# Four-layer graph network: later layers' weights loaded after layer 1, rows of the adjacency asked for two tiles ahead, and the heads' grid points spread by DMA

## What was changed

Weights and biases that only layers 3 and 4 need are taken out of the loads among layer 1's blocks. They are loaded after layer 1's last product, and the small steps that use them follow layer 2's norm on VectorE, with three small products on TensorE. The natural rows are asked for two tiles ahead, and VectorE makes a tile's scaled features before its minimum and diagonal. The grid points `MN` of all heads are turned by one matmul into 78 rows, copied, written to a DRAM tensor and read back, each head's row repeated over 128 partitions, by the queue that also loads the ring; the matmuls that spread them and the copies behind these are gone.

```diff
-        MN = sb("MN", [P, TILES, HEADS], BF16)
+        MN = sb("MN", [P, HEADS, TILES], BF16)
+        points = pieces[:].rearrange("p a q -> p (a q)")[0:Q78, 0:P]
...
-            k = [(dst, d[name]) for dst, name in ((W0[:], "W0"), (W1[:], "W1"), (W1T, "W1T"), (a1, "a12"), (W2[:], "W2"),
-                                                   (gW[:], "gW"), (gWT, "gWT"), (ga, "ga"), (gru[:], "gru"))]
-            k += [(b0[:], d["b0"].to_broadcast([P, F])), (b2_two[:, 0], d["b2"][0:1].to_broadcast([P, F])),
-                  (b2_two[:, 1], d["b2"][1:2].to_broadcast([P, F]))]
+            early = [(dst, d[name]) for dst, name in ((W0[:], "W0"), (W1[:], "W1"), (W1T, "W1T"), (a1, "a12"))]
+            early += [(b0[:], d["b0"].to_broadcast([P, F]))]
+            late = [(dst, d[name]) for dst, name in ((W2[:], "W2"), (gW[:], "gW"), (gWT, "gWT"), (ga, "ga"), (gru[:], "gru"))]
+            late += [(b2_two[:, 0], d["b2"][0:1].to_broadcast([P, F])), (b2_two[:, 1], d["b2"][1:2].to_broadcast([P, F]))]
             for e in range(2):
-                k += [(gb[:, e, 1:4].rearrange("p a f -> p (a f)"), d["gbi"][e:e + 1].to_broadcast([P, G3])),
-                      (stage[:, e], d["gbh"][e:e + 1, F:].to_broadcast([P, 2 * F])),
-                      (gb[:, e, 0], d["gbh"][e:e + 1, 0:F].to_broadcast([P, F]))]
-            assert 16 * len(k) == W_ALL
+                late += [(gb[:, e, 1:4].rearrange("p a f -> p (a f)"), d["gbi"][e:e + 1].to_broadcast([P, G3])),
+                         (stage[:, e], d["gbh"][e:e + 1, F:].to_broadcast([P, 2 * F])),
+                         (gb[:, e, 0], d["gbh"][e:e + 1, 0:F].to_broadcast([P, F]))]
+            assert 16 * len(early) == W_EARLY and 16 * len(late) == W_LATE
             def nat_load(t):
                 if t >= 4:
...
             nat_load(0)
             sp.dma_start(x[:], d["x"]).then_inc(x_in, 16)
             nat_load(1)
-            nat_load(2)
             for t in range(TILES):
-                for dst, src in k[WEIGHTS_A_TILE * t:WEIGHTS_A_TILE * (t + 1)]:
+                for dst, src in early[WEIGHTS_A_TILE * t:WEIGHTS_A_TILE * (t + 1)]:
                     sp.dma_start(dst, src).then_inc(weights_in, 16)
                 for b, (o_, w) in enumerate(BLOCKS):
                     n = t * NB + b
                     sp.wait_ge(ring_free, n + 1)
                     ge(sp, pos_done, n + 1 - CHUNKS)
                     sp.dma_start(ring[:, n % CHUNKS, 0:w], d["adjB"][b, t, :, 0:w]).then_inc(ring_in[n % CHUNKS], 16)
-                if t + 3 < TILES:
-                    nat_load(t + 3)
+                if t + 2 < TILES:
+                    nat_load(t + 2)
+            sp.wait_ge(z_done, 2 + GROUPS)
+            for dst, src in late:
+                sp.dma_start(dst, src).then_inc(late_in, 16)
...
+                if b == SUMS + 2 and t == SPREAD_AT:
+                    sp.wait_ge(points_out, 1)
+                    sp.dma_start(points_kept.rearrange("k (t p) -> (k t) p", p=P), points).then_inc(points_written, 16)
+                    sp.wait_ge(points_written, 16)
+                    for k in range(HEADS):
+                        sp.dma_start(tops[k], points_kept[k:k + 1].to_broadcast([P, NP])).then_inc(points_in[k], 16)
...
-            def point_copy(k, b, bank):
-                o_, w = BLOCKS[b]
-                act.wait_ge(mb_done, k * NB + b + 1)
-                A_(tops[k][:, o_:o_ + w], ps[:, bank, 0:w], ACT.Copy).then_inc(mb_out, 1)
             for b in range(2, NB - 1):
                 edge_cell(2 * b - 2)
                 edge_cell(2 * b - 1)
-                for q in POINTS0[b]:
-                    point_copy(0, q, 2 + q % 2)
+                if b == SUMS + 1:
+                    act.wait_ge(points_turned, 1)
+                    A_(points, ps[0:Q78, 2, 0:P], ACT.Copy).then_inc(points_out, 1)
...
             def weight_products():
-                pe.wait_ge(weights_in, W_ALL)
+                pe.wait_ge(weights_in, W_EARLY)
                 mm(ps[:, 7, 0:2], lhsT=W1T, rhs=a1, start=True, stop=True)
-                for k in range(HEADS):
-                    mm(ps[:, 7, 2 + 2 * k:4 + 2 * k], lhsT=gWT[:, k], rhs=ga[:, k], start=True, stop=True)
                 mm(ps[:, 7, P:2 * P], lhsT=lone[:].to_broadcast([P, P]), rhs=W1[:], start=True, stop=True).then_inc(wprod, 1)
...
+            pe.wait_ge(late_in, W_LATE)
+            for k in range(HEADS):
+                last = mm(ps[:, 6, 2 * k:2 * k + 2], lhsT=gWT[:, k], rhs=ga[:, k], start=True, stop=True)
+            last.then_inc(late_prod, 1)
...
-                def spread_points(k, b, bank, before):
-                    if k == 0:
-                        pe.wait_ge(win_done, NB)
-                    ge(pe, mb_out, before)
-                    for tt, t in enumerate(tiles_of(b)):
-                        last = mm(ps[:, bank, tt * P:(tt + 1) * P], lhsT=MN[:, t, k:k + 1].to_broadcast([P, P]), rhs=ident16,
-                                  start=True, stop=True)
-                    last.then_inc(mb_done, 1)
+                def turn_points():
+                    pe.wait_ge(win_done, NB)
+                    mm(ps[0:Q78, 2, 0:P], lhsT=MN[:].rearrange("p k t -> p (k t)"), rhs=ident16, start=True,
+                       stop=True).then_inc(points_turned, 1)
                 def gates_and_points(b):
                     between = {4: lambda: edge_gates(2 * b - 2), 14: lambda: edge_gates(2 * b - 1)}
-                    for k, q in enumerate(POINTS0[b]):
-                        between[18 + 2 * k] = lambda q=q: spread_points(0, q, 2 + q % 2, q - 1)
+                    if b == SUMS + 1:
+                        between[18] = turn_points
                     return between
...
                                 head_product(k - 1, t - 1, 7)
-                            if t + 4 in POINTS and k + 1 < HEADS:
-                                if k:
-                                    pe.wait_ge(zh_out, k * NB)
-                                b = POINTS.index(t + 4)
-                                spread_points(k + 1, b, 7, (k + 1) * NB + b)
...
+            def late_steps():
+                ve.wait_ge(late_prod, 1)
+                step(v.tensor_copy(v6[:], ps[:, 6, 0:2 * HEADS].rearrange("p (k a) -> p a k", a=2)))
+                check(steps[0], V6_READY)
+                step(v.tensor_tensor(b2[:], b2_two[:, 0], b2_two[:, 1], ALU.add))
+                check(steps[0], B2_READY)
+                step(v.tensor_tensor(gb[:, :, 1:3].rearrange("p e a f -> p e (a f)"),
+                                     gb[:, :, 1:3].rearrange("p e a f -> p e (a f)"), stage, ALU.add))
+                split_bias()
...
             def scan(t):
-                ve.wait_ge(summed, t + 1)
-                ge(ve, diag_done, t)
-                v.tensor_reduce(mn[:, t:t + 1], nat[t % 4], AX.X, ALU.min)
-                v.tensor_tensor(hb[:, 0], nat[t % 4][:, t * P:(t + 1) * P], ident[:], ALU.mult).then_inc(nat_used, 1)
                 ve.wait_ge(sd_done, t + 1)
                 v.reciprocal(D[:, t:t + 1], sd[:, t:t + 1]).then_inc(D_done, 1)
                 ve.wait_ge(D_done, t + 1)
                 if t >= 4:
                     ve.wait_ge(ring_free, CHUNKS + (t - 3) * NB)
                 v.tensor_scalar(scaled[:, t % 4], x[:, t], D[:, t:t + 1], None, ALU.mult).then_inc(xs_done, 1)
+                ve.wait_ge(summed, t + 1)
+                ge(ve, diag_done, t)
+                v.tensor_reduce(mn[:, t:t + 1], nat[t % 4], AX.X, ALU.min)
+                v.tensor_tensor(hb[:, 0], nat[t % 4][:, t * P:(t + 1) * P], ident[:], ALU.mult).then_inc(nat_used, 1)
                 ve.wait_ge(nat_used, t + 1)
                 v.tensor_reduce(dg[:, t:t + 1], hb[:, 0], AX.X, ALU.add).then_inc(diag_done, 1)
...
                     if t == 0:
-                        ve.wait_ge(mb_out, (k + 1) * NB)
+                        ve.wait_ge(points_in[k], 16)
```

More of the change, by code:

```diff
@@ L170, in program @@
         V_kept = nc.dram_tensor("V_kept", [P, NP], F32, kind="Internal").ap()
+        points_kept = nc.dram_tensor("points_kept", [HEADS, NP], BF16, kind="Internal").ap()
         weights_in = sem("weights_in")
@@ L178, in program @@
         gl_row = sem("gl_row")
+        late_in = sem("late_in")
         consts = sem("consts")
         wprod = sem("wprod")
+        late_prod = sem("late_prod")
         nat_in = [sem(f"nat_in{k}") for k in range(4)]
@@ L272, in program @@
         win_done = sem("win_done")
-        mb_done = sem("mb_done")
-        mb_out = sem("mb_out")
+        points_turned = sem("points_turned")
+        points_out = sem("points_out")
+        points_written = sem("points_written")
+        points_in = [sem(f"points_in{k}") for k in range(HEADS)]
         row_in = [sem(f"row_in{s}") for s in range(3)]
@@ L332, in program @@
         CONSTS = 6 + 2 * WINDOWS
-        W_ALL = 16 * 18
+        W_EARLY, W_LATE = 16 * 5, 16 * 13
         R2 = NB * TILES
@@ L353, in program @@
         SUMS = 3
-        POINTS0 = {b: [] for b in range(NB)}
```

(36 more changed lines are left out.)

## The computation

```python
def reference(x, adj, ...):
    x = _layernorm(x + relu(D * (adj + I) * D @ (x @ W) + b))           # layer 1, D = 1/sqrt(row sums of adj + I)
    x = _layernorm(x + relu(softmax(where(adj > 0, leaky(f1 + f2.T), -9e15)) @ (x @ W)))   # layer 2
    x = _layernorm(x + concat([(adj > 0) @ x, (adj < 0) @ x]) @ Wn + bn * diag(adj)
                     + (adj @ x) @ We + be * diag(adj))                 # layer 3
    # layer 4: adj without its diagonal; a GRU cell on adj @ x, and the mean of 3 attention heads into a second GRU cell
    heads = mean(softmax(where(adj > 0, e_plus[None], where(adj < 0, e_minus[None], -9e15))) * adj @ (x @ Wk) for k in range(3))
    x = _layernorm(x + diag(adj) * gru_edge(adj @ x, x) + diag(adj) * gru_node(heads, x))
    return x
```

## Baseline

| | |
|---|---|
| measured | 1486.07 us, median of 3 (1486.05 to 1487.77) |
| the profiled execution | 1483.14 us, span 1481.3 us |
| busy share of the span | TensorE matmul 91%, VectorE 62%, ScalarE 37%, GpSimd 16% |
| chain that ended last | PE 79%, DMA 11%, DVE 5%, ACT 2% |
| in it, by line | heads' matmul L1257 29%, ring loads 11%, L1100 10%, L1065 10%, L1012 9%, L1059 5%, L941 3% |
| DMA | 318.76 MB, mean 215 GB/s |

### One profiled run, no edit

The page is one execution under the profiler, slowest core; times in us unless marked ns, Lnnn a source line. Parts: engine busy times, 40 slices in busy tenths (PEclk is TensorE's granted clock), DMA queues, the critical chain, the costliest instruction groups (busy, mean ns, idle before and its releaser), DMA issues.

```text
span 1481.3 us, 12149 instructions
## 1 busy us (share of the span) xinstructions
PE 1355.2 (91%) x4299; PEld 680.8 (46%) x4299; DVE 922.8 (62%) x1333; ACT 547.0 (37%) x479; POOL 231.4 (16%) x235
## 2 busy tenths in 40 slices
PE   3687878799988999998999999999999999999994
PEld 1333334344443444455655455644445444544551
DVE  5788988888864000003116263599878987898565
ACT  4334433767740000000111001456564556455323
POOL 0000002660020000000000000134321322123111
PEclk9899998799998999999899999999999999999997
DMA  9999993000025767647457338688876888688201
GB/s 382 399 402 403 406 402 116 1 0 0 0 87 164 192 193 195 195 148 224 156 173 231 124 101 298 209 321 321 298 279 248 326 298 295 234 321 317 99 0 48
DMA packets 99947, 318.76 MB, mean 215 GB/s; under 512 B 11041, under 2 KB 26272, under 8 KB 86304
## 3 DMA queue, kind: packets, MB, share of 16 engines
q1 hardware_dynamic: 99872, 317.83, 61.1%
HBM read 314.38 MB, written 3.41 MB: 215 GB/s over the span
## 4 chain that ended last, share of the span: by engine, by line
PE 79%; DMA 11%; DVE 5%; ACT 2%; SPq 2%; issue 1%; POOL 0%; ACTq 0%; DVEq 0%
PE ps L1257 29%; DMA ring<-in_adjB 11%; PE ps L1100 10%; PE ps L1065 10%; PE ps L1012 9%; PE ps L1059 5%; PE ps L941 3%; PE ps L1162 2%; PE ps L1282 1%; PE ps L1239 1%; PE ps L1081 1%; PE ps L1283 1%; SPq L447 1%; PE ps L1042 1%; PE ps L1082 1%; PE ps L1121 1%
## 5 line engine op out<-in xcount | busy, mean ns | idle before, releaser
L1257 PE MATMUL ps<-arena,x 128*128 128x512 f32 (+1 forms) x1092 | 442.0, 563 | 2.9 <-ACT shared L840 1.6
L1257 PEld LDWEIGHTS ps<-arena,x 128*128 128x128 f32 x1092 | 204.9, 190 | 230.9 <-issue 225.2
L833 ACT ACTIVATE arena<-arena,bench 128x3328 f32<-128x3328 bf16 x78 | 239.9, 3077 | 190.9 <-PE ps L1257 178.6
L941 PE MATMUL ps<-ring,bench 128*128 128x512 f32 (+1 forms) x364 | 172.6, 620 | 54.9 <-DMA ring<-in_adjB 54.9
L1893 DVE TENSOR_TENSOR arena<-arena,ring 128x3328 f32<-128x3328 f32 x51 | 185.6, 3639 | 27.4 <-ACT arena L833 25.3
L1065 PE MATMUL ps<-ring,x 128*128 128x512 f32 (+1 forms) x364 | 175.7, 564 | 0.0
L1100 PE MATMUL ps<-ring,x 128*128 128x512 f32 (+1 forms) x364 | 157.4, 586 | 3.8 <-DVE x L1428 3.8
L941 PEld LDWEIGHTS ps<-ring,bench 128*128 128x128 f32 x364 | 71.6, 208 | 133.5 <-issue 100.9
L1614 DVE SCALAR_TENSOR_TENSOR bench<-b,cols,ps 128x128 f32<-128x128 f32 x26 | 7.3, 343 | 200.4 <-PE ps L1042 200.4
L614 POOL TENSOR_TENSOR ring<-ring,nid 128x128 f32<-128x128 f32 x51 | 90.1, 1767 | 221.2 <-DMA ring<-in_adjR 221.2
L1059 PE MATMUL ps<-arena,shared 128*128 128x512 fp8e4 (+1 forms) x364 | 103.4, 366 | 8.9 <-DVE shared L1441 8.9
(11 more groups left out here) (287 smaller groups left out, 1490.9 us busy)
## 6 DMA issues: line engine op xcount, KB each, us to landing
ring<-in_adjB SPq DMA_DIRECT2D x468, 256.0 KB, 3.6
ring<-in_adjR SPq DMA_DIRECT2D x51, 1664.0 KB, 8.2
arena<-in_adjR SPq DMA_DIRECT2D x27, 1664.0 KB, 8.5
shared<-in_adj SPq DMA_DIRECT2D x7, 1664.0 KB, 14.5
es<-in_adj SPq DMA_DIRECT2D x7, 1664.0 KB, 14.3
xT<-in_adj SPq DMA_DIRECT2D x6, 1664.0 KB, 14.3
ring<-in_adjB SPq DMA_DIRECT2D x78, 128.0 KB, 2.5
y<-in_adj SPq DMA_DIRECT2D x6, 1664.0 KB, 14.5
```

What stands on the lines that cost most here:

```text
L833: A_(E[n % 3], below[n % 3], ACT.Exp, bias=tt_[:, t * HEADS + k:t * HEADS + k + 1], scale=-WIN).then_inc(e_exp, 1)
L941: mm(ps[:, b, 0:w], lhsT=scaled[:, t % 4], rhs=ring[:, n % CHUNKS, 0:w], start=(t == 0), stop=(t == TILES - 1)).then_inc(ring_free, 1)
L1257: last = mm(ps[:, b, 0:w], lhsT=x[:, t], rhs=E[n % 3][:, o_:o_ + w], start=(t == 0), stop=(t == TILES - 1))
```

## On the chip

About level: a run takes 0.31% less time than it did.

The kernel with the change took 1481.69 us (median of 9 runs, 1477.81 to 1482.74), against 1486.73 us before (median of 9, 1486.05 to 1487.98): ratio 0.9969, 95% interval 0.9959 to 0.9980. It is faster by some 5 us where 12.5 to 13 were forecast. The profiled execution took 1480.52 us, span 1478.8 us. The profiled execution of before (1483.14 us) lies under all its timed runs above, so a difference of these two traces shows only 2.5 us of the 5; the traces are used here to see where time went, the timed runs for how much.

What follows compares the result with a forecast made beforehand. Layer 1 was taken as bound by its loads, at its end by TensorE; layer 4 by TensorE. Sum: 6 (layer 1) + 7.5 (matmuls) - 1 (ring stall) = 12.5 us, so 1473.5 us, range 1468 to 1480.

Steps and rivals of the forecast that it cites:

- the part on layer 1: Layer 1: fewer loaded weights and natural rows asked for one tile later were counted as a gain of 6 us.
- The stall at the ring: Layer 4: new loads behind a write that is waited for hold up the ring; 1 us of stall allowed.
- the 6.3 us of the new reads: Layer 4: the new loads, 2.56 MB, were put at 6.3 us at 404 GB/s.
- the some 14 us of products: Layer 4: the ring's 13 chunks were said to cover some 14 us of products while the new loads run.
- The matmuls taken away: Layer 4: spreading matmuls of 7.8 us, a third before the heads, two thirds in them; gain counted as 7.5 us.
- the weights that leave: Layer 1's loads: 2.30 MB of weights leave, which at 404 GB/s is 5.7 us.
- the rows' order: Layer 1's end: with rows asked for one tile later only two tiles run back to back, worth up to 1.8 us.
- VectorE did not give it back: Layer 1's end: VectorE's last minimum, 3.61 us, starts later and may give back the up to 1.8 us.
- the feared stall of the ring in each tile: Layer 1: minimum waits for later rows, each of 26 tiles loses 0.8 us, making 1494 us; chance of slower 0.06.
- The late weights' own cost: Layer 2: late weights land where nothing loads, their small steps fall into VectorE's idle time behind the norm; counted as nothing.

## Afterwards

### Why the prediction was wrong in size

The direction was right. The main cause of the outcome, 5 us faster and not 12.5: the part on layer 1 saves about what was forecast, but in layer 4 one small write that the loading queue waits for empties the ring of blocks and costs 7 us, which eats all that the removed matmuls bring. With the wait for that write moved 12 ring blocks on, and nothing else changed, the kernel took 1475.87 us, ratio 0.9937 to before, against 0.9969 for the change as made, and in its trace the stretch from the general product's fifth block to the heads fell from 83.1 to 76.0 us.

1. **The stall at the ring, allowed with 1 us: the step that failed.** The forecast expected the detour of the grid points over DRAM to hold up the ring, set the 6.3 us of the new reads against the some 14 us of products that the ring's chunks cover, and gave the write ahead of the reads no duration. The cover was right: from the write's issue at 890.11 us TensorE needed 14.4 us to reach the missing block. The hold-up was 19.0 us: 9.21 for the write, about 7 of them with some 2.7 MB of earlier loads still being moved and about 2 with the DMA engines nearly idle; 1.35 for issuing the reads; 8.39 for the reads and the next block. The difference is the 4.63 us that TensorE stood idle. After it the clock was at the low level (0.50), and the next 7 products took 8.3 us where they take 6.0 at full clock (10 in 8.6 us with the wait 12 blocks later): another 2.3 us. Both went when the queue loaded on while the write was under way. That the bytes fit under the products held there: with the reads running, TensorE stayed busy for all of 8 us at full clock.

The Trainium skill says in "DMA: Bandwidth & Descriptors", under "Anatomy of one DMA — SWDGE (gpsimd) path", that most of the fixed cost of a transfer that GpSimd issues is the confirmation that its last byte is in the target memory, and that this is longest for a write to HBM. This write was issued by SyncE; its trace agrees in kind: the DMA engines' share was 0.04 at 898 to 900 us, and the write counted as landed at 899.32.

2. **The matmuls taken away: 7.8 us of busy time, counted as 7.5 us of path.** Heads to end became 3.8 us shorter, and the stretch ahead of the heads, with the wait out of the way, 0.7 us. That is 4.5 us. The 7.8 us were the busy time of the group, in which the modelled end of a row of records reaches into the next product: ahead of the heads four in a row are busy for 0.39 us, but the next product starts 0.22 us after the first of them. That is 56 ns each, which makes 4.4 us for 78. The agreement is in the sum: by this price the 52 in the heads are 2.9 us and the 26 ahead of them 1.5, part of which went into a new wait of 0.6 us for ScalarE.

3. **Layer 1: 6 us, measured 5.5 to 7.0 in three traces with the same code there.** The sum was about right, its parts were not: the forecast gave 5.7 us to the weights that leave and up to 1.8 to the rows' order. In the traces the late weights alone end layer 1 only 2.9 us earlier, with 4.6 us won on the loads and 1.7 lost again to a low clock in the tail; asking for the rows two tiles ahead brings 2.6 to 4.1 us more there. VectorE did not give it back, and the feared stall of the ring in each tile did not come: the DMA engines kept their 404 GB/s. In timed runs the late weights alone are worth 6.7 us by the medians, of which the traces place only these 2.9.

4. **The clock, not in the sum: +3.0 us between layer 3 and the window sums.** There TensorE does two stretches of small products, and the clock stays at its low level for 13.7 and 10.2 us where it was 10.2 and 6.8; each costs 1.6 us. Layer 3 ahead of them is 1.0 us longer and the ring's first block 1.2 shorter. In all TensorE worked at the low clock for 32.2 us of this stretch instead of 25.8, which at half the speed is an estimate of 3.2 us. All five traces with the rows two tiles ahead show the longer low stretches, none of the three with three ahead; in the five the clock falls sooner after such a stretch has begun. It takes away what the rows' order brings: 1478.89 us with late weights and the new order, 1479.18 with the late weights alone, in the same series, which is no difference clear of noise. Why the clock goes with the order is open, and one trace of each kernel cannot tell whether it always does.

5. **The late weights' own cost: counted as nothing, and nothing was seen.** From layer 2's last product to layer 3's first it is 8.9 us in both traces; the small products with the late weights lie in that gap, which a wait for VectorE ends in both.

### What to carry to other kernels

A small write that a loading queue waits for costs the queue the time to move what is still ahead of it and the time until the write counts as landed, here about 7 and 2 us, and no load goes out in that time. Add that whole interval to the transfers behind it and set it against the cover of the buffer ring; if it is longer, put the wait some loads after the write, so that the queue goes on. And when matmuls are taken away, price them by the distance from start to start in a row of them (here 56 ns each), not by the busy time of their group (here 100 ns each).

### What the runs showed of the hardware that was not expected

A 19.5 KB write took 9.21 us from issue to landing behind some 2.7 MB that earlier loads on the same queue still had to move, and 8.71 us in the kernel before with only the way of the grid points changed. An idle time of 4.63 us brought TensorE's clock from 1.00 to 0.50, and the first products behind it cost about half as much again as the idle time itself (2.3 us). In and behind a stretch of the same small products that began at the same time after the start, the clock was at 0.50 for 6.8 us in one kernel and 10.2 us in another; it fell 4.9 us after the first of them in the one and 2.0 in the other. Up to there the two kernels differ in layer 1, hundreds of microseconds earlier; why the clock differs is open.
